# Top-k cross attention: keys in two fp32r parts, and a turned bf16 penalty added in PSUM before the exponential

### What does this kernel compute?

```python
Q = (q @ Wq + bq).reshape(B, L, N_HEADS, RANK).transpose(0, 2, 1, 3)      # 16 heads, rank 32
K = (k @ Wk + bk).reshape(B, S, N_HEADS, RANK).transpose(0, 2, 1, 3)      # S = 12544
V = (v @ Wv + bv).reshape(B, S, N_HEADS, D_HEAD).transpose(0, 2, 1, 3)    # D_HEAD = 16
scores = jnp.einsum('bhlr,bhsr->bhls', Q, K) / jnp.sqrt(jnp.float32(RANK))
scores = scores + pos_bias
kth = jax.lax.top_k(scores, 32)[0][..., -1:]
attn = jax.nn.softmax(jnp.where(scores >= kth, scores, -jnp.inf), axis=-1)
out = jnp.einsum('bhls,bhsd->bhld', attn, V)
```

### Which lines change?

Keys and queries are split into two fp32r parts instead of three bf16 ones, so a score tile takes two matmuls over 96 rows instead of four over 128. Scores use one PSUM buffer, the turned tile now alternates between two. In pass two VectorE writes a bf16 penalty (0, or -32768 below the threshold), POOL adds the bias to the scores, TensorE turns both and adds them in PSUM, and ScalarE takes the exponential out of PSUM. Values are loaded from SyncE's queue instead of POOL's, and POOL's part of the key split is gone.

```diff
-NPART = 3
+NPART = 2
 RP = R * NPART
+KR = RP + R
+BIG = 32768.0
-        key_rows = nc.dram_tensor("key_rows", (H * RP, S_LEN), BF16, kind="Internal").ap()
+        key_rows = nc.dram_tensor("key_rows", (H * RP, S_LEN), FP32, kind="Internal").ap()
...
-        def turned(hB, t):
-            return psAf if isinstance(hB, int) and hB >= H - 2 and t % 2 else psTf
+        def turned(t):
+            return (psTf, psAf)[t % 2]
...
# SyncE, key stage
-                    sp.wait_ge(s_k1, u + 1)
-                    sp.dma_start(key_parts[rows, 0, cols], part1[g]).then_inc(s_kw[g], 16)
-                    sp.wait_ge(s_k2, u + 1)
-                    sp.dma_start(key_parts[rows, 1, cols], part2[g]).then_inc(s_kw[g], 16)
-                    sp.wait_ge(s_k3, u + 1)
-                    sp.dma_start(key_parts[rows, 2, cols], part3[g]).then_inc(s_kw[g], 16)
+                    sp.wait_ge(s_r, u + 3)
+                    sp.dma_start(key_parts[rows, :, cols], key_hl[g]).then_inc(s_kw[g], 16)
...
# POOL
-                nc.gpsimd.tensor_tensor(out=part3[g], in0=rest[g % 2], in1=part2[g],
-                                        op=ALU.subtract).then_inc(s_k3, 1)
...
+            def shift_tile(hB, par, t):
+                m = hB * NT + t
+                pool.wait_ge(s_msk, m + 1)
+                pool.wait_ge(s_t1, m + 1)
+                pool.nop(nofuse=True)
+                nc.gpsimd.tensor_scalar(shifted[:, slot(par, t), :], scores2[:, par, t * TW:(t + 1) * TW], 1.0,
+                                        nbias[:, par:par + 1], ALU.mult, ALU.add).then_inc(s_y, 1)
...
# ScalarE
-            def take_part2(t, g):
-                act.wait_ge(s_r, G * t + g + 3)
-                nc.scalar.activation(part2[g], rest[g % 2], ACT.Copy).then_inc(s_k2, 1)
...
                 nc.scalar.activation(scores2[:, par, t * TW:(t + 1) * TW].rearrange("p (a n) -> p a n", a=2),
-                                     psA[t % 2][:, :, 0:HW], ACT.Copy).then_inc(s_cp, 1)
-
-            def exps(hB, par, t):
...
-                nc.scalar.activation(probs[:, slot(par, t), :], scores2[:, par, t * TW:(t + 1) * TW], ACT.Exp,
-                                     bias=nbias[:, par:par + 1]).then_inc(s_exp, 1)
...
+                                     psA[0][:, :, 0:HW], ACT.Copy).then_inc(s_cp, 1)
+
+            def take_exp(hB, t):
...
-                nc.scalar.activation(pt[:, t % 2, :], turned(hB, t)[:, 0:TW], ACT.Copy).then_inc(s_e0, 1)
+                nc.scalar.activation(pt[:, t % 2, :], turned(t)[:, 0:TW], ACT.Exp).then_inc(s_e0, 1)
...
# TensorE
-            def score_tile(hA, t):
+            def score_tile(hA, par, t):
...
-                    pe.wait_ge(s_cp, n - 1)
+                    pe.wait_ge(s_cp, n)
                 for a_ in range(2):
-                    cols = kring[:, (t % KRING) * TW + a_ * HW:(t % KRING) * TW + (a_ + 1) * HW]
-                    for b in range(2):
...
-                        last = nc.tensor.matmul(psA[t % 2][:, a_, 0:HW], lhsT, cols, start=(b == 0), stop=(b == 1))
+                    cols = kring[0:KR, (t % KRING) * TW + a_ * HW:(t % KRING) * TW + (a_ + 1) * HW]\
+                        .bitcast(F32R)
+                    last = nc.tensor.matmul(psA[0][:, a_, 0:HW], qcur[0:KR, par, :].bitcast(F32R), cols, start=True, stop=True)
...
+                pe.wait_ge(s_msk, m + 1)
+                pe.wait_ge(s_y, m + 1)
+                pe.wait_ge(s_e0, m + 1)
                 for c in range(TC):
                     cols = slice(c * P, (c + 1) * P)
-                    last = nc.tensor.transpose(turned(hB, t)[:, cols], probs[:, slot(par, t), cols], ident[:, :])
+                    nc.tensor.matmul(turned(t)[:, cols], shifted[:, n, cols], ident[:, :], is_transpose=True,
+                                     start=True, stop=False)
+                    last = nc.tensor.matmul(turned(t)[:, cols], pen[:, n, cols], ident_b[:, :], start=False,
+                                            stop=True)
                 last.then_inc(s_t1, 1)
...
# VectorE
-                both = probs[:, n:n + 2, :].rearrange("p a n -> p (a n)")
-                nc.vector.scalar_tensor_tensor(out=both, in0=scores2[:, par, t * TW:(t + 2) * TW],
-                                               scalar=thr[:, par:par + 1], in1=both, op0=ALU.is_ge,
-                                               op1=ALU.mult).then_inc(s_msk, 2)
+                dve.wait_ge(s_t1, hB * NT + t + 2)
+                nc.vector.tensor_scalar(pen[:, n:n + 2, :].rearrange("p a n -> p (a n)"),
+                                        scores2[:, par, t * TW:(t + 2) * TW], thr[:, par:par + 1], -BIG, ALU.is_lt,
+                                        ALU.mult).then_inc(s_msk, 2)
```

More of the change, by code:

```diff
@@ L60 @@
 LINKS = 11
+VLOAD_T = 10
 FLAG_T = 9
@@ L96, in perceiver_block @@
         select = sb("select", [P, VW])
-        kring = sb("kring", [P, KRING * TW], BF16)
-        probs = sb("probs", [P, 4, TW])
+        w_tail = sb_below("w_tail", [P, DK * 2 * DI + CI * D], FP32)
+        kring = sb("kring", [P, KRING * TW])
+        shifted = sb("shifted", [P, 4, TW])
+        pen = sb("pen", [P, 4, TW], BF16)
         pt = sb("pt", [P, 2, TW])
-        qstack = sb("qstack", [P, H, 2, P], BF16)
+        qcur = sb("qcur", [P, 2, P])
         cand = sb("cand", [P, 2, NT * NSUB * 8])
@@ L110, in perceiver_block @@
         ident = sb("ident", [P, P])
+        ident_b = sb("ident_b", [P, P], BF16)
         stats = sb("stats", [P, 6])
@@ L141, in place @@
             return v
-        half = TW // 2
         ctx_sb = [place(TC * D).rearrange("p (c d) -> p c d", c=TC) for _ in range(2)]
         ctxT_hi, ctxT_lo = [[ctx_split[:, j, i] for i in range(2)] for j in range(2)]
-        rest_at = at[0]
-        rest = [place(TW) for _ in range(2)]
-        part1, part2, part3 = [[place(half).bitcast(BF16) for _ in range(G)] for _ in range(3)]
+        parts_at = at[0]
+        key_hl = [place(NPART * TW).rearrange("p (s n) -> p s n", s=NPART) for _ in range(G)]
         vfull = [place(H * VT) for _ in range(2)]
@@ L239, in perceiver_block @@
         s_qw = sem("q_rows_written")
-        s_qs = sem("q_stack_loaded")
+        s_qs = [sem(f"q_head_in{i}") for i in range(2)]
         s_tp = sem("ctx_transposed")
@@ L244, in perceiver_block @@
         s_kp = sem("key_projected")
[L245 to L248, removed]
+        s_k1 = sem("key_high_ready")
+        s_r = sem("key_low_ready")
         s_kw = [sem(f"key_rows_written{g}") for g in range(G)]
@@ L254, in perceiver_block @@
         s_cp = sem("scores_in_sbuf")
[L255 to L259, removed]
+        s_msk = sem("penalty_ready")
+        s_y = sem("shifted_ready")
+        s_t1 = sem("shifted_turned")
+        s_e0 = sem("exp_ready")
         s_pv = sem("weighted_sum_added")
@@ L285, in perceiver_block @@
         block = ctx.enter_context(nc.Block())
-        KW = 16 * NPART
+        KW = 16
         SMALL = 11
@@ L570, in _ @@
                 value_writes(t, t)
-            sp.wait_ge(s_qp, 5)
-            sp.wait_ge(s_one, 5)
+            sp.wait_ge(s_qp, 1)
             for n in range(NPART):
-                sp.dma_start(qry_parts[:, :, n, :, :], qstage[:, n]).then_inc(s_qw, 16)
-            sp.dma_start(qry_fourth, qstage[:, NPART]).then_inc(s_qw, 16)
+                sp.dma_start(qry_parts[:, :, n, :], qstage[:, 0]).then_inc(s_qw, 16)
+            sp.dma_start(qry_rest, qstage[:, 1]).then_inc(s_qw, 16)
             with sp.Fori(1, NT // 2 - 2) as i:
@@ L582, in _, with load_queries @@
                     value_writes(2 * i + j, j)
+            def load_queries(h, par):
+                sp.dma_start(qcur[0:RP, par, :], qry_high[bass.ds(h * RP, RP), :])\
+                    .then_inc(s_qs[par], 16)
+                sp.dma_start(qcur[RP:KR, par, :], qry_low[bass.ds(h * R, R), :])\
+                    .then_inc(s_qs[par], 16)
             sp.wait_ge(s_qw, 16 * (NPART + 1))
-            sp.dma_start(qstack[0:RP, :, :, :], qry_rows.rearrange("(h p) b q -> p h b q", p=RP)).then_inc(s_qs, 16)
-            sp.dma_start(qstack[RP:P, :, :, :], qry_again.rearrange("(h p) b q -> p h b q", p=R)).then_inc(s_qs, 16)
+            for h in range(2):
+                load_queries(h, h)
             def stream(h, t):
@@ L590, in stream, with load_values, stream_head @@
                 slot = slice((t % KRING) * TW, (t % KRING + 1) * TW)
-                sp.dma_start(kring[0:RP, slot], key_rows[bass.ds(h * RP, RP), cols]).then_inc(s_kin[t % KRING], 16)
-                sp.dma_start(kring[RP:P, slot], key_parts[bass.ds(h * R, R), 0, cols]).then_inc(s_kin[t % KRING], 16)
+                sp.dma_start(kring[0:RP, slot], key_rows[bass.ds(h * RP, RP), cols])\
+                    .then_inc(s_kin[t % KRING], 16)
+                sp.dma_start(kring[RP:KR, slot], key_parts[bass.ds(h * R, R), 0, cols])\
+                    .then_inc(s_kin[t % KRING], 16)
+            def load_values(h, par):
+                src = value_rows[h] if isinstance(h, int) else \
```

(145 more changed lines are left out.)

58 lines of the change are left out of this document (21 added, 37 removed).

### Where does the old version spend its time?

How to read it: one execution, slowest core, us unless ns; L and a number is a source line. 1 busy time by engine, 2 the same in 40 slices (tenths; PEclk the granted TensorE clock), 3 DMA queues, 4 the chain that set the end, 5 groups by cost and what they waited for, 6 DMA issues and landing times.

```text
span 965.7 us, 22872 instructions
## 1 busy us (share of the span) xinstructions
PE 809.4 (84%) x7476; PEld 598.3 (62%) x7476; DVE 768.7 (80%) x1616; ACT 728.7 (75%) x837; POOL 138.4 (14%) x88
## 2 busy tenths in 40 slices
PE   5989999989965888988888888888888788868547
PEld 4889999979722555555555555555555555546437
DVE  3565555545588998998999899899899899998575
ACT  3445555635655999999999899899899999977410
POOL 2335354534500000000000000000000000042000
PEclk9989999999986999999999999999999999988759
DMA  6677989899884343343332343333334335410000
GB/s 189 218 235 263 282 294 290 290 309 284 272 260 129 95 125 100 113 124 91 119 124 87 121 126 86 119 102 113 115 92 127 116 87 138 144 38 1 1 0 7
DMA packets 117141, 140.69 MB, mean 146 GB/s; under 512 B 15665, under 2 KB 114225, under 8 KB 117073
## 3 DMA queue, kind: packets, MB, share of 16 engines
q1 hardware_dynamic: 113424, 125.10, 42.5%
q0 software_dynamic: 2304, 14.68, 4.5%
q10 hardware_dynamic: 1344, 0.14, 0.1%
HBM read 85.49 MB, written 54.39 MB: 145 GB/s over the span
## 4 chain that ended last, share of the span: by engine, by line
PE 36%; DVE 31%; issue 16%; ACT 10%; DMA 3%; DVEq 2%; SPq 1%; POOL 0%; ACTq 0%; POOLq 0%
PE psA L856 12%; DVE cand L1119 11%; DVE probs L1109 10%; PE psT L936 6%; PE psA L916 5%; ACT scores L774 4%; ACT probs L782 4%; PE psO L873 3%; PE psM L873 3%; PE psT L845 2%; DVE probs L1099 2%; DMA kring<-key_rows 2%; DMA scores<-in_ctx 2%; ACT pt L789 1%; PE psA L394 1%
## 5 line engine op out<-in xcount | busy, mean ns | idle before, releaser
L1119 DVE MAX8 cand<-scores 128x8 f32<-128x224 f32 x896 | 280.4, 378 | 6.7 <-ACT scores L774 6.2
L936 PE MATMUL psT<-ident,probs 128*128 128x128 f32 x1470 | 213.2, 286 | 80.3 <-DVE probs L1109 75.9
L936 PEld LDWEIGHTS psT<-ident,probs 128*128 128x128 f32 x1470 | 162.9, 144 | 131.3 <-DVE probs L1109 99.9
L782 ACT ACTIVATE probs<-scores,nbias 128x896 f32<-128x896 f32 x224 | 233.5, 1043 | 1.2 <-DVEq L1173 1.2
L916 PE MATMUL psA<-kring,qstack 128*128 128x448 bf16 x896 | 215.5, 367 | 13.8 <-DMA kring<-key_rows 9.8
L774 ACT ACTIVATE scores<-psA 128x896 f32<-128x896 f32 x224 | 204.1, 915 | 30.2 <-PE psA L916 16.7
L1109 DVE SCALAR_TENSOR_TENSOR probs<-scores,thr,probs 128x1792 f32<-128x1792 f32 x98 | 203.5, 2076 | 28.4 <-ACT probs L782 12.1
L789 ACT ACTIVATE pt<-psT 128x896 f32<-128x896 f32 x210 | 192.9, 918 | 11.3 <-PE psT L936 8.0
L856 PE MATMUL psA<-ctx_split,wkv_split 128*128 128x448 f32 x672 | 150.2, 373 | 0.0
L916 PEld LDWEIGHTS psA<-kring,qstack 128*128 (+1 forms) x896 | 88.8, 101 | 73.4 <-issue 20.2
L722 ACT ACTIVATE scores<-psA,bk 128x896 bf16<-128x896 f32 x56 | 56.4, 1008 | 97.8 <-PE psA L856 97.8
(11 more groups left out here) (135 smaller groups left out, 606.9 us busy)
## 6 DMA issues: line engine op xcount, KB each, us to landing
key_rows<-scores SPq DMA_DIRECT2D x168, 224.0 KB, 2.8
kring<-key_rows SPq DMA_DIRECT2D x224, 168.0 KB, 2.3
value_rows<-scores SPq DMA_DIRECT2D x14, 1024.0 KB, 6.0
vhead<-value_rows POOLq DMA_DIRECT2D x16, 896.0 KB, 5.2
scores<-in_ctx SPq DMA_DIRECT2D x14, 896.0 KB, 8.4
kring<-key_rows SPq DMA_DIRECT2D x224, 56.0 KB, 2.2
kring<-in_L_attn_W_in SPq DMA_DIRECT2D x1, 1024.0 KB, 4.9
scores<-in_L_ffn_k SPq DMA_DIRECT2D x1, 1024.0 KB, 6.5
```

The lines of the kernel that those rows point to most:

```text
L782: nc.scalar.activation(probs[:, slot(par, t), :], scores2[:, par, t * TW:(t + 1) * TW], ACT.Exp, bias=nbias[:, par:par + 1]).then_inc(s_ex ...
L936: last = nc.tensor.transpose(turned(hB, t)[:, cols], probs[:, slot(par, t), cols], ident[:, :])
L1119: nc.vector.max(cand[:, par, 8 * i:8 * i + 8], scores2[:, par, i * SUB:(i + 1) * SUB]).then_inc(s_max, 1)
```

### How fast was the old version?

| | |
|---|---|
| time, median of 3 runs | 967.45 us (963.74 to 968.67) |
| span of the profiled execution | 965.7 us |
| PE, PEld, DVE busy | 809.4, 598.3, 768.7 us |
| ACT, POOL busy | 728.7, 138.4 us |
| L774 ACT, copy of the scores | 224 of 915 ns |
| L782 ACT, exponential | 224 of 1043 ns |
| L789 ACT, copy of the turned tile | 210 of 918 ns |
| key_rows written | 168 DMAs of 224 KB |
| kring read | 224 DMAs of 168 KB, 224 of 56 KB |

### Did it help?

New time over old: 0.9961, so close to no change.

The changed kernel takes 962.32 us (median of 20 runs, 960.35 to 964.94) against 966.70 us before (20 runs, 962.20 to 969.27): a ratio of 0.9961, 95% interval 0.9951 to 0.9971. The profiled executions are 962.5 and 965.7 us long.

A forecast was written before the change was run, and what follows sets the result against it. TensorE was taken to set the pace of pass two at 2.6 us per tile. From 967 us, 20 less there, 7 more in the first two heads and 4 more for key rows gave 958 us, range 910 to 1012.

The forecast's parts named there:

- 7 us for the alternation of score and copy: First two heads: one PSUM score buffer makes a tile about 1.55 us against VectorE's 1.3; 28 x 0.25 = 7 us more.
- TensorE sets the pace of the pipeline: Pass two: ScalarE falls to some 1.85 us per tile, VectorE needs at most 2.55, so TensorE paces at 2.6 us.
- 2.6 us per tile and 20 us less in all: Pass two: score falls to 0.48 us, turn grows to 1.55; tile 2.6 us instead of 2.70, 196 x 0.1 = 20 us less.
- The last two heads "come out even": Last two heads of the kernel: no net gain or loss from the change.
- 4 us more for larger key rows: Key loading: rows grow from 6 to 8 bytes per element with DMA engines already 0.89 busy; 4 us more allowed.
- The other side: Pass two: unhidden alternating weight loads, 0.15 us per added matmul, tile 2.95 us, kernel about 1020 us; slower overall given 0.38.

### Why was the prediction wrong?

The forecast was 958 us, from 20 us less in the pipeline of heads, 7 us more in the first two heads and 4 us more in the key stage. The kernel took 962.3 us against 966.7. The direction and the range held, but the gain is 4.4 us where 9 were forecast, and a change within 0.5% had been given the least chance, 0.14.

**The cause of the small gain, shown.** The pipeline of heads became 19.2 us shorter and the two heads that are scored ahead of it 19.0 us longer. There a single PSUM buffer makes score and copy alternate, TensorE idles half of the time, and its granted clock falls to 0.51 (1.2 GHz). With a second score buffer in these two heads alone the kernel takes 947.6 us; with the one buffer and useless turns that keep TensorE at a clock of 1.00 it takes 949.8 us.

**The step that failed: 7 us for the alternation of score and copy, as 0.25 us for each of the 28 tiles of the first two heads.** The mechanism was right and the size was not, because the step took the score at full clock. It forecast 1.55 us per tile; the tile took 2.18 us, and 1.74 us when TensorE was kept at full clock. Measured against the kernel before, whose 27 intervals average some 1.5 us, the alternation by itself costs about the 0.25 us that was forecast and the clock another 0.44 us, 12 us in all. That the 0.25 came out is luck: both tiles are 0.2 us longer than the prediction had them (1.5 instead of 1.3 us before). The prediction took VectorE's load from a window that reaches 36 us into the pipeline; in the first two heads alone VectorE was busy 35.8 of 47.4 us. There was a warning: a clock of 0.86 in that window, from 280 to 340 us. Here a change that takes work away from TensorE and makes it wait more had to be priced at the lower clock.

**TensorE sets the pace of the pipeline: right.** ScalarE's three operations per tile became two, VectorE's mask of 2.08 us for two tiles became a penalty of 1.14 us, and TensorE became the limit. With the penalty matmuls left out, so that nothing is masked, an ordinary head fell from 34.5 to 32.7 us and the kernel to 911.1 us. With each score multiplied twice, so that it has four matmuls per tile as before the key split, it rose to 1056.5 us. So the halved score is what pays for the seven added matmuls; the exponential that ScalarE lost would have bought nothing without it.

The Trainium skill, "VectorE: DVE Perf Modes", section "Mode 2×_2P — use both read ports for one tensor", says that a VectorE operation with one tensor input in SBUF can give two results per cycle even in fp32, and one with two tensor inputs cannot. The trace agrees: the penalty, fp32 in and bf16 out, took 1138 ns over 1792 columns, the mask with its second input 2077 ns.

**The forecast of 2.6 us per tile and 20 us less in all: right in sum, by errors that cancel.** The added matmul was priced at 0.1 us and cost 0.06 (the turn grew from 0.82 to 1.22 us), the halved score at 0.48 us and took 0.59, so a tile takes 2.38 us and ordinary heads gained 28 us over 14 of them. But the places between heads cost 19.9 us instead of 14.4. Before, VectorE stood still there for 2.3 to 2.5 us, six times. Now TensorE does at the four jumps back of its loop, for 2.9 to 3.2 us and with half clock behind it, and these four heads are 3.9 to 4.9 us longer than an ordinary one. With TensorE's loop written out they lost 2.8 to 3.9 us of that each, and the kernel took 949.2 us. This was in no term of the sum.

The Trainium skill, "Runtime: NRT & Kernel Launch", section "Instruction fetch mechanics", says that a taken branch to a target outside the instructions at hand makes the engine wait for a fetch. The traces agree: in each of the four standstills a load of TensorE's instructions begins, and with the loop written out the longest of these waits fell from 3.2 to 1.0 us. With the penalty matmuls left out the loop is shorter, no instructions are loaded between 455 and 720 us, and such heads are only 0.7 us longer than an ordinary one.

**The last two heads "come out even": wrong by a few us.** They have no scoring beside them, so the longer turn isn't paid for: the last interval between thresholds grew from 25.9 to 29.2 us and the stretch behind it from 112.4 to 114.3. Without the penalty matmuls the two are 2.9 and 9.8 us shorter.

**Key stage, 4 us more for larger key rows: wrong sign.** The DMA share rose from 0.89 to 0.98, and a key tile took 16.28 us in the steady part, as before. The stage ended 4.9 us earlier, for a reason that the prediction did not look at: the query split on VectorE went from 5.9 to 1.1 us, and behind the long one TensorE had stood still for 3.1 us and then lost its clock. With 5.0 us of copies put behind the short split, the stage ended 5.0 us later again. That kernel took 976.1 us, 13.8 more than the changed one. Of the 9 us beyond this stage its profiled execution, only 9.5 us longer, shows 5.1 in the pipeline, where VectorE stood still beside instruction loads again; the rest stays open. So the direction was luck: pipeline and first heads cancel, and the gain that is left is this stage's.

**The other side, that fp32 and bf16 weight loads in turn can't hide behind the matmuls, did not come:** an added matmul cost 0.06 us, far from the 0.15 us that it needed. Its time of about 1020 us was also a little low by its own figures: 0.35 us more on each of 196 tiles makes 1027.

### What carries over to other kernels?

A buffer that is given up is paid where the pipeline is not yet full: check the first and last stages, not only the steady one. Where the change makes TensorE wait between short bursts, price its work at the lower clock. When a loop body grows, look at the instruction queues and at what the jump back costs on that engine; here writing TensorE's loop out was worth 13 us.

### What was not expected of the hardware?

- Seven useless turns of the identity per tile made the kernel 12.6 us faster (962.3 to 949.8 us): they hold TensorE's granted clock at 1.00 where it was 0.51.
- Heads at which TensorE's loop jumps back were 3.9 to 4.9 us longer than ordinary ones at 60 matmul and weight-load records per tile and 28 tiles per loop, and under 1 us longer at 46 records per tile. From 470 to 700 us TensorE's instruction queue brought 28 packets with 60 records per tile and 26 with 64 (each score multiplied twice), and none with 46 or with 50 (the kernel before). So the length of the loop decides here whether its instructions are loaded anew; at which length this begins was not looked for.
- Eleven more VectorE instructions in the key stage brought back instruction loads and standstills of 2.8 to 3.1 us in VectorE's loop over heads, hundreds of us later.
- The first cast of 512 columns to bf16 in the old query split took 1.68 us on VectorE while POOL was at work, the second, of the same shape and with POOL idle, 0.43 us. The Trainium skill, "GPSIMD Engine Reference", says in the row "SBUF interfaces" of its specifications that they are shared with VectorE; here this is seen in the traces only and was not tried.
